# Three matmuls without a reader ahead of each slot in the head of a body

**Profile.** The page is one execution under the profiler, slowest core; times in us unless marked ns, Lnnn a source line. Parts: engine busy times, 40 slices in busy tenths (PEclk is TensorE's granted clock), DMA queues, the critical chain, the costliest instruction groups (busy, mean ns, idle before and its releaser), DMA issues. The chain is left out here.

```text
span 4092.8 us, 47190 instructions
## 1 busy us (share of the span) xinstructions
PE 2907.0 (71%) x14488; PEld 1735.8 (42%) x14488; DVE 2516.1 (61%) x7322; ACT 1468.1 (36%) x2843; POOL 1004.0 (25%) x866
## 2 busy tenths in 40 slices
PE   0005558886898778876888688868887899799334
PEld 0003344554455444553555444544554455455223
DVE  3445765776567566757476747664775356454688
ACT  0001213453345424542355235523453345255111
POOL 0344423112312232114121412232211000100455
PEclk9997769998789879987899699968988999799556
DMA  2434433223232142215131414232322011110220
GB/s 58 88 50 65 90 85 47 68 47 81 49 64 55 37 94 55 63 20 109 32 85 17 98 31 102 23 87 42 70 47 62 16 47 32 47 32 16 52 62 20
DMA packets 178433, 229.56 MB, mean 56 GB/s; under 512 B 42980, under 2 KB 134670, under 8 KB 178126
## 3 DMA queue, kind: packets, MB, share of 16 engines
q1 hardware_dynamic: 154958, 178.49, 15.9%
q0 software_dynamic: 23168, 47.49, 11.1%
HBM read 137.75 MB, written 25.17 MB: 40 GB/s over the span
## 5 line engine op out<-in xcount | busy, mean ns | idle before, releaser
L1144 ACT ACTIVATE probs<-pc 128x512 f32<-128x512 f32 (+3 forms) x1536 | 735.7, 492 | 1241.6 <-PE acc L1050 621.8
L834 POOL DMA_INDIRECT feats<-table,idx x724 | 716.5, 990 | 1815.2 <-DVE agg L1370 1189.1
L1427 DVE CUSTOM_DVE_ANT_0 ring_m<-ring_m,mask_max 128x128 f32<-128x128 f32 (+3 forms) x1024 | 498.6, 498 | 558.2 <-PE ring_m L994 542.9
L1034 PE MATMUL pc<-qs,ks 128*128 128x512 f32 (+3 forms) x1536 | 685.8, 454 | 109.1 <-ACT qs L1121 80.9
L994 PE MATMUL ring_m<-ks,qs 96*128 96x512 f32 (+3 forms) x1536 | 632.0, 444 | 142.3 <-issue 61.4
L1050 PE MATMUL acc<-probs,values 128*64 128x512 f32 (+3 forms) x3072 | 631.1, 535 | 0.0
L1431 DVE TENSOR_REDUCE mrow<-ring_m 128x1 f32<-128x512 f32 x512 | 350.8, 685 | 252.1 <-PE ring_m L994 238.5
L1034 PEld LDWEIGHTS pc<-qs,ks 128*128 128x128 f32 x1536 | 305.4, 200 | 355.9 <-ACT probs L1144 175.0
L994 PEld LDWEIGHTS ring_m<-ks,qs 96*128 96x128 f32 x1536 | 330.3, 222 | 226.8 <-DVE mrow L1427 93.1
L1050 PEld LDWEIGHTS acc<-probs,values 128*64 128x64 f32 x3072 | 198.9, 145 | 277.8 <-issue 231.6
L863 POOL TENSOR_TENSOR outs<-outs,pad 128x1024 f32<-128x1024 f32 x32 | 68.2, 2131 | 1003.3 <-DVE outs L1462 1003.2
(11 more groups left out here) (252 smaller groups left out, 4445.5 us busy)
## 6 DMA issues: line engine op xcount, KB each, us to landing
adj<-in_adj SPq DMA_DIRECT2D x128, 512.0 KB, 4.6
qs<-parts_h SPq DMA_DIRECT2D x192, 128.0 KB
qs<-probs SPq DMA_DIRECT2D x96, 128.0 KB
qs<-parts_l SPq DMA_DIRECT2D x96, 128.0 KB
feats<-table,idx POOLq DMA_INDIRECT x724, 4.6
x_d<-x SPq DMA_DIRECT2D x16, 512.0 KB, 4.2
ks<-parts_h SPq DMA_DIRECT2D x64, 128.0 KB, 2.4
scratch<-in_x SPq DMA_DIRECT2D x8, 512.0 KB, 6.3
```

The lines of the kernel that those rows point to most:

```text
L834: nc.gpsimd.indirect_dma_start(feats[h][:, slot - h * HALF[0], :], None, table[:, :], bass.IndirectOffsetOnAxis(ap=idx[:, t, slot:slot + 1 ...
L1034: last = nc.tensor.matmul(pc[k % 2][:, 0:w], ks[:, n, cols(j)], qs[p // 2 % 2][:, n, s0:s0 + w], start=True, stop=not own)
L1144: nc.scalar.activation(probs[k % PROBS][:, 0:w], pc[k % 2][:, 0:w], ACT.Exp, scale=SCALE).then_inc(pr_ready, 1)
L1427: nc.vector.tensor_tensor_reduce(out=src[:, 0:w], in0=src[:, 0:w], in1=mask_max[:, HALF_N - w:], scale=1.0, scalar=-3.4e38, op0=ALU.add, o ...
```

**Old kernel.**

- median of three runs: 4115.43 us (4094.01 to 4141.44)
- profiled execution: 4094.43 us, span 4092.8 us
- mean granted TensorE clock: 0.859
- TensorE matmul busy: 2907.0 us (71%), 14488 instructions
- VectorE busy: 2516.1 us (61%)
- ScalarE busy: 1468.1 us (36%)
- GpSimd busy: 1004.0 us (25%)

**Reference program.**

```python
x = x + _L0_gnn_ref(adj, _layernorm(x), ...)   # max over the first 25 neighbours, dense layer
x = x + _L0_ffn_ref(_layernorm(x), ...)        # one of 32 experts for each node
x = x + _L1_gnn_ref(_layernorm(x), adj, ...)   # relation-typed softmax over the neighbours
x = x + _L1_ffn_ref(_layernorm(x), ...)        # below
...
sx = jnp.einsum('bsh,ndh->bnsd', x, hl_w) + hl_b[None, :, None, :]
q = jnp.einsum('bnsd,neod->bneso', sx, wq)     # 4 heads x 4 experts
k = jnp.einsum('bnsd,nod->bnso', sx, wk)
v = jnp.einsum('bnsd,nod->bnso', sx, wv)
scores = jnp.einsum('bnesd,bntd->bnest', q, k) * d ** 0.5 + causal
att = jax.nn.softmax(scores, axis=-1)
qkv = jnp.einsum('bnest,bntd->bnesd', att, v)
```

**Change tried.** In each body with maps, ahead of the work of each of the 36 head slots, TensorE gets three bf16 matmuls of 128x128 against 128x512 into the bank acc. Nothing reads their result, and no semaphore is tied to them; the first weighted sum of the body starts acc anew.

```diff
+IDLE_MATMULS = 3
...
                         k = slot - HEAD
                         if maps is not None:
                             jobs = maps_jobs(slot)
+                            if k < 0:
+
+                                for _ in range(IDLE_MATMULS):
+                                    nc.tensor.matmul(acc[:, :], identb[:, :], mask_max[:, :], start=True, stop=True)
                             for name in jobs:
                                 if name[0] == "fold":
                                     maps_job(name)
```

**Effect.** Slower: a run takes 0.61% more time than it did.

| | before | with the change |
|---|---|---|
| median, 19 runs each | 4112.44 us (4094.01 to 4141.44) | 4139.39 us (4124.51 to 4172.47) |
| ratio, 95% interval | | 1.0061 (1.0041 to 1.0081) |
| profiled execution | 4094.43 us | 4143.92 us |
| span, mean granted TensorE clock | 4092.8 us, 0.859 | 4142.3 us, 0.887 |

What follows compares the result with a forecast made beforehand. In the max slots TensorE was not taken to set the pace (VectorE busy 25.43 of 28 us); behind the head its low clock binds. Per body 2 + 3 + 2.5 - 6 = 1.5 us, about 12 over eight: 4125 us, range 4050 to 4200.

Steps and rivals of the forecast that it cites:

- no change beyond 1%: Whole kernel: the likeliest case, time within 1% of before, chance 0.41.
- 2 us lost in the projections: Projection slots: waits take in most of what the matmuls of twelve slots add, leaving an estimated 2 us delay per body.
- 5.5 lost in the max slots: Max slots, per body: 3 us lost, plus 2.5 us for the clock falling in the stacking wait in half the heads.
- 6 gained behind the head: After the head: work that takes TensorE 14.91 us at clock 0.54 should take about 9, 6 us back per body.
- Three matmuls take 0.66 us of TensorE at the high clock and 1.14 at the low one: Each head slot: the three added matmuls cost TensorE 0.66 us at the high clock or 1.14 us at the low one.
- TensorE's order: Max slots: matmuls stand in front of real work; at the high clock TensorE needs 25.2 of 28 us, 3 us lost.
- 5 more in half the heads: Max slots: 5 us more lost where the clock still falls in the stacking wait and must rise again, say half the heads.
- the clock stays low through the max slots: Max slots, strongest way to slower (slower: chance 0.32): TensorE needs 46.2 us instead of 28, eight bodies add 146 us.

**Why the prediction was right, and which step of it failed.**

The forecast was no change beyond 1%, 4125 us; measured were 4139.4 us against 4112.4, a ratio of 1.0061 (1.0041 to 1.0081). The main cause of the slowdown is the delay that the matmuls make in the 24 max slots, where TensorE writes a block of scores and VectorE takes its row maxima: over the eight bodies (iterations) of the launch the stretch from the first of these blocks to the first score grew from 224.1 to 250.8 us, 26.7 us, about what the kernel lost. With the matmuls in the max slots alone the stretch grew by 32.9 us and the kernel took 1.0068 (1.0043 to 1.0093) of before; with them in the projection slots alone, the twelve slots ahead of these, it grew by 1.3 us and the kernel took 1.0028 (1.0002 to 1.0053). That the max slots carry the loss is shown by these two; that it is the delay inside them, and not what follows them, rests on profiles of one execution each and on the experiments below.

The forecast added up three terms for each body: 2 us lost in the projections, 5.5 lost in the max slots, 6 gained behind the head (the first 36 slots of a body), 1.5 us lost in all. The kernel lost 3.4 us per body. Part of the hit is luck: both losses were priced too high, which made up for much of a gain that did not come.

- *Three matmuls take 0.66 us of TensorE at the high clock and 1.14 at the low one.* Right enough: 21 in a row took 4.70 us at the high clock, and three at the low one took 0.94 us in the first max slots and 1.28 us in the second projection slot.
- *The projections take the matmuls in with 2 us of delay in each body.* With the whole change they cost nothing there: from a body's last weighted sum to the next first block of maxima it is 356.9 us in seven turns, 358.8 before. The first transposition comes later (126.1 us for seven turns, 111.5 before), and the projections behind it are quicker (262.0 us in eight bodies, 279.3 before), at a granted clock of 0.91 to 0.97 in seven of them. With the matmuls in the projection slots alone the seven turns were 7.7 us longer. Without those of the first slot the kernel took 1.0063 (1.0034 to 1.0091), no better.
- *In the max slots 3 us are lost to TensorE's order, and 5 more in half the heads because the clock falls in the wait for the stacked operands.* The mechanism was right, the size was 3.3 us on average instead of 5.5. Where the clock stays at 1.00 nothing is lost, in the seventh body (27.34 us, 27.18 before) or, with that wait filled by matmuls, in the first (29.76 us, 30.18 before): TensorE keeps up with VectorE there, in the seventh body with 23.80 us of work against 22.28. Where it falls in the wait, the first slots run at 1.2 GHz with three matmuls ahead of each block, VectorE waits 2.4 us for the second to fourth blocks, which it did not before, and 2.6 of the 3.2 us lost in the fifth body go there. So TensorE's order alone, forecast at 3 us, cost nothing in these two bodies; it cost where the clock had fallen. The same seventh body lost 3.2 us (30.34 us at 0.89) when the matmuls stood in the max slots alone and the clock fell ahead of them. With the wait filled by 21 matmuls the max slots lost 14.1 us instead of 26.7, the stretch ahead of them grew by 5.2 us, and the kernel took 1.0037 (1.0015 to 1.0059), an interval that overlaps that of the change. The last body, with less other work on VectorE, lost 8.3 us alone (15.53 to 23.86): there TensorE sets the pace.
- *Behind the head, work that takes 14.91 of 16 us at 0.54 will take 9, 6 us back in each body.* This is the step that failed, and it had two faults. The stretch was read in one body, the second, and that body is the exception: its first nine scores took 19.63 us at 0.66, while in six others they took 16.0 to 16.2 us at 0.83 or 0.84, because the clock had risen 5 us after the first score. At 1.00 throughout they take 15.2 us, with TensorE busy for 13.2, so there was 1 us to gain and not 6. And the clock did not stay up: the matmuls end with the head, TensorE waits 1.39, 0.68, 0.45 and 0.21 us around the first score, and the clock falls into work that TensorE sets the pace of. The nine scores took 20.3 to 20.5 us in six bodies. In place of 6 us back, this stretch was 2.9 us longer on average (23.5 us over eight bodies).
- *The rival, the clock stays low through the max slots, 4260 us.* It did not happen: the granted clock there rose from 0.50 to 0.87 and more.

The fall behind the head looks like a second cause nearly as large as the first, 23.5 us in the profile. It is not shown to be one. With eleven more matmuls in those waits the clock stayed at 1.00, the nine scores took 15.2 us in place of 20.3, and the kernel still took 1.0055 (1.0030 to 1.0081) of before, since the sixteen scores behind them now ran at 0.88 to 0.92 (41.9 to 43.5 us in seven bodies, 39.3 at 1.00 in most bodies of the change) and the slots after those were longer too. With this wait and the stacking wait filled and the first slot left free the kernel took 1.0078 (1.0051 to 1.0106).

What stays open is why the low clock comes back some 25 us after the first score when it is kept away from there. The waits just ahead of its return do not decide it alone: in the fifth body TensorE waits 1.27 and 1.41 us for ScalarE in the next sixteen scores, with the same work at the same spacing, both before, where the clock stayed at 1.00, and with the eleven matmuls, where it fell. In one body of the kernel that filled both waits and left the first slot free it did not come back: the nine scores took 15.14 us and the next sixteen 39.30. No run here filled the waits of those later slots.

**What to carry to other kernels.**

Matmuls that only hold up the clock made no kernel here faster. They shortened stretches that TensorE runs at the low clock (the projections behind the first transposition from 279.3 to 262.0 us), and they cost their full time wherever they stand in front of such work in TensorE's order. If they are tried, they belong into waits, sized by the wait, and not ahead of each piece of work: with the one wait filled the max slots lost about half as much, though the time is not clear of that of the change. Before counting on a gain, read the stretch in several iterations of the loop; one iteration of eight was the exception here. And a stretch made quicker proves nothing until the time agrees: here one was shortened by a quarter over the eight bodies, and the kernel did not get faster.

**What the runs showed of the hardware.**

TensorE's clock fell from 1.00 to 0.50 after short waits alone: 1.39, 0.68, 0.45 and 0.21 us around the first score, with work between them. With the first three filled it stayed at 1.00 there in eight bodies of eight. But short waits did not always do it: 1.27 and 1.41 us in the sixteen scores behind left the clock at 1.00 in the fifth body of the kernel before. And low clock kept away from one stretch turned up in the next: the sixteen scores behind took 41.9 to 43.5 us at 0.88 to 0.92 in seven of those bodies, where most bodies of the change took 39.3 us at 1.00.
